# An expert layer on one core: where the final products stand, and the order of the loads of x and W

## The edit

All finals come behind unit 7, none within units 5 to 7. Of the two batches of x of a unit, the first is loaded ahead of the unit's R21 and the second behind it. gate_w is no longer padded (32 KB instead of 128 KB), and its product with A has A as the stationary operand, 16 matmuls of 8 columns, whose result needs no transpose and no sum of four parts. The ids are loaded behind unit 2, and the small table made of them on VectorE moves to unit 3. The two opening matmuls with zeros have half the columns.

```diff
-    window_final = {(5, "end"): 0, (6, "mid"): 1, (6, "end"): 2, (7, "mid"): 3, (7, "end"): 4}
...
-        final_banks = [ps_F] * INSIDE
         turn = [[ps_X, ps_Y], [ps_Z, ps_W], [ps_B, ps_L], ps_F]
-        final_banks += [turn[i % 4] for i in range(len(OUTSIDE))]
+        final_banks = [turn[f % 4] for f in range(len(finals))]
...
                 if BxT_duo(u) is not None:
-                    for d in range(DUO):
-                        load_x(BxT_duo(u) + d)
+                    load_x(BxT_duo(u))
                 load_W(u, R21)
-            for f in OUTSIDE[:-1]:
+                if BxT_duo(u) is not None:
+                    load_x(BxT_duo(u) + 1)
+                if u == FIRST_FAST:
+                    sp.dma_start(ids_sb[:], ids.rearrange("(a b) -> a b", a=1).to_broadcast([P, NB])).then_inc(ids_landed, DMA)
+            for f in range(len(finals) - 1):
                 sp.wait_ge(F_added, 2 * f + 2)
                 store(sp, f)
...
-                early = 4 if (u, "mid") in window_final else 2
+                early = 2
                 some_rows(u - 1, 0, early)
...
-                store_final(u - 1, "end")
...
-                store_final(u, "mid")
...
             sums_of_A()
             plain_parts(0)
-            slot_table()
             logits_table()
...
                 sum_T4(u)
-                add_window(u, "mid")
+                if u == ROUTE_FROM:
+                    slot_table()
                 if sums_duo(u) is not None:
                     route(sums_duo(u))
                 parts_C22_C12(u)
                 if u < LAST:
                     sum_T1(u + 1)
-                add_window(u, "end")
...
                 for k in range(K):
-                    n = k % QUADS
-                    part = nc.tensor.matmul(ps_F[0][n * Q:(n + 1) * Q, 0:P], gate_sb[:, k, :],
-                                            A_T[:, k, :, 0:FOUR, :].rearrange("p h a r -> p h (a r)"),
-                                            start=(k < QUADS), stop=(k >= K - QUADS), tile_position=(0, n * Q))
...
-            def AG_transpose():
-                pe.wait_ge(AG_T_copied, 1)
-                nc.tensor.transpose(ps_F[1][:, 0:P], AG_T[:], ident[:]).then_inc(AG_done, 1)
+                    for ah in range(2):
+                        part = nc.tensor.matmul(ps_F[1][ah * T:(ah + 1) * T, 0:E],
+                                                A_T[:, k, ah, 0:FOUR, :].rearrange("p a r -> p (a r)"), gate_sb[:, k, :],
+                                                start=(k == 0), stop=(k == K - 1), tile_position=(0, ah * T))
...
                 if g_duo(u) is not None:
                     g_transposes(g_duo(u))
-                window(u, "mid")
                 product_P6(u)
                 product_P7(u)
                 product_P5(u)
                 if BxT_duo(u) is not None:
                     BxT_product(BxT_duo(u))
-                window(u, "end")
                 if u == LAST:
                     g_transposes(LAST_DUO)
                 product_P4(u)
-            for f in OUTSIDE:
+            for f in range(len(finals)):
                 final(f)
```

More of the change, by code:

```diff
@@ L49, in adaln_ffn @@
     NA = E = NB
-    K = gate_w.shape[1] // Q
+    K = gate_w.shape[1] // NB
     HALF = K // 2
@@ L117, in adaln_ffn @@
     finals = [(b, 0) for b in range(NB)] + [(b, 1) for b in range(NB)]
-    window_final = {(5, "end"): 0, (6, "mid"): 1, (6, "end"): 2, (7, "mid"): 3, (7, "end"): 4}
-    INSIDE = len(window_final)
-    OUTSIDE = list(range(INSIDE, 2 * NB))
     def duo(d):
@@ L162, in adaln_ffn @@
         B_sb = sb("B_sb", [P, NA, C * R])
-        gate_sb = sb("gate_sb", [P, K, Q])
-        AG = sb("AG", [P, E])
-        AG_T = sb("AG_T", [P, P])
+        gate_sb = sb("gate_sb", [P, K, E])
         AG_own = sb("AG_own", [P, NA, E])
@@ L208, in adaln_ffn @@
         last_banks = final_banks[-1] + [final_banks[-4][0]]
-        LAST_BANK_HAD = OUTSIDE[-4]
-        zeros = C_sb[1][:, 0, :]
+        LAST_BANK_HAD = (len(finals) - 4)
+        zeros = C_sb[1][:, 0, 0:N]
         plain_banks = [[ps_Z, ps_W], [ps_X, ps_Y]]
@@ L232, in adaln_ffn @@
         folded = sem("folded")
-        AG_T_done = sem("AG_T_done")
-        AG_T_copied = sem("AG_T_copied")
         AG_done = sem("AG_done")
@@ L334, in _ @@
             sp.dma_start(gate_sb[:].rearrange("p k e -> p (k e)"), gate_w).then_inc(gate_landed, DMA)
-            sp.dma_start(ids_sb[:], ids.rearrange("(a b) -> a b", a=1).to_broadcast([P, NB])).then_inc(ids_landed, DMA)
             load_W(1, R21)
@@ L342, in _ @@
                 if BxT_duo(u) is not None:
-                    for d in range(DUO):
-                        load_x(BxT_duo(u) + d)
+                    load_x(BxT_duo(u))
                 load_W(u, R21)
-            for f in OUTSIDE[:-1]:
+                if BxT_duo(u) is not None:
[3 more added lines that the diff above has]
+            for f in range(len(finals) - 1):
                 sp.wait_ge(F_added, 2 * f + 2)
                 store(sp, f)
[L349 to L352, removed]
+            sp.wait_ge(F_added, 2 * (len(finals) - 1) + 1)
+            store(sp, (len(finals) - 1), 0, CB // 2)
+            sp.wait_ge(F_added, 2 * (len(finals) - 1) + 3)
+            store(sp, (len(finals) - 1), CB - 1, CB)
             sp.wait_ge(stored, (len(finals) + 2) * DMA)
@@ L465, in copy_GT @@
                 nc.scalar.copy(GT[:, b:b + DUO, :].rearrange("p b s -> p (b s)"), ps_B[:]).then_inc(GT_copied, DUO)
[L467 to L476, removed]
+            some_rows(0, 0, 8)
             for u in range(FIRST_FAST, UNITS):
                 copy_chain(u, "P1")
-                early = 4 if (u, "mid") in window_final else 2
+                early = 2
                 some_rows(u - 1, 0, early)
@@ L497, in _ @@
             copy_last_rows(act, nc.scalar.copy, rows_copied, rows_at(LAST - 1), 0, 0)
-            store_final(LAST, "end")
             copy_last_rows(act, nc.scalar.copy, rows_copied, rows_at(LAST - 1), 1, 0)
-            act.wait_ge(F_added, 2 * OUTSIDE[-1] + 2)
-            store(act, OUTSIDE[-1], CB // 2, CB - 1)
+            act.wait_ge(F_added, 2 * (len(finals) - 1) + 2)
+            store(act, (len(finals) - 1), CB // 2, CB - 1)
         @block.vector
@@ L546, in logits_table @@
                 dve.wait_ge(own_steps, 3)
[L547 to L550, removed]
+                dve.wait_ge(AG_done, 2)
+                table_step(nc.vector.tensor_tensor(AG_own[:], ps_F[1][:, 0:E].unsqueeze(1).to_broadcast([P, NA, E]),
                                                   own[:].unsqueeze(2).to_broadcast([P, NA, E]), ALU.mult))
@@ L613, in add @@
                     nc.vector.tensor_tensor(v, v, final_banks[f][j][:], ALU.add).then_inc(F_added, 1)
-            def add_window(u, window):
-                if (u, window) in window_final:
-                    add(window_final[u, window])
             def W_of(u, q):
@@ L705, in _ @@
                 copy_last_rows(dve, nc.vector.tensor_copy, last_rows, 0, ah, 1)
-            for f in OUTSIDE[:-1]:
+            for f in range(len(finals) - 1):
                 add(f)
-            b, blk = finals[OUTSIDE[-1]]
+            b, blk = finals[(len(finals) - 1)]
             for n, (begin, end) in enumerate(((0, 2), (2, 3), (3, CB))):
-                dve.wait_ge(F_done, 2 * OUTSIDE[-1] + n + 1)
+                dve.wait_ge(F_done, 2 * (len(finals) - 1) + n + 1)
                 v = x_keep[:, b, blk * CB + begin:blk * CB + end, :].rearrange("p c s -> p (c s)")
@@ L730, in plain_part @@
                 return nc.tensor.matmul(plain_banks[u][ah][e * T:(e + 1) * T, columns], lhs,
-                                        W_pair[:, at:at + columns.stop - columns.start], start=(u > 0 and n == 0 and k == 0),
+                                        W_pair[:, at:at + columns.stop - columns.start], start=(n == 0 and k == 0 and columns.start == 0),
                                         stop=(n == 3 and k == 1), tile_position=(0, e * T), skip_group_check=(u == 0))
@@ L851, in final @@
                     pe.wait_ge(part_made, part_at(LAST, "C21"))
-                if f == OUTSIDE[-1]:
+                if f == (len(finals) - 1):
                     pe.wait_ge(F_added, 2 * LAST_BANK_HAD + 2)
@@ L855, in final @@
                     acc = final_banks[f][cc // 2][:, (cc % 2) * S:(cc % 2 + 1) * S]
-                    if f == OUTSIDE[-1] and cc == CB - 1:
+                    if f == (len(finals) - 1) and cc == CB - 1:
                         acc = last_banks[2][:, 0:S]
@@ L859, in final @@
                                             start=True, stop=True)
-                    if cc % 2 or f == OUTSIDE[-1] and cc == CB - 2:
+                    if cc % 2 or f == (len(finals) - 1) and cc == CB - 2:
                         part.then_inc(F_done, 1)
@@ L864, in _ @@
             for acc in plain_banks[0]:
-                nc.tensor.matmul(acc[:], zeros[:, 0:P], zeros, start=True, stop=True)
```

(26 more changed lines are left out.)

## The computation

```python
# x (8, 256, 1024), A (8, 1024, 16), B (8, 16, 1024), gate_w (1024, 8), expert_w (8, 1024, 1024), ids (8,), all f32
Bx  = einsum('bni,bri->bnr', x, B[ids])            # rank 16
h   = einsum('bnr,bor->bno', Bx, A[ids])
logits = einsum('bsh,he->bse', h, gate_w)
top_vals, top_idx = top_k(logits, 2)
w_e = einsum('bsk,bske->bse', softmax(top_vals), one_hot(top_idx, 8))
out = einsum('bseo,bse->bso', einsum('bsh,eho->bseo', h, expert_w), w_e)
return x + out
```

## The kernel as it stood

| | |
|---|---|
| median of 3 runs | 160.41 us (160.21 to 160.58) |
| the profiled execution, its time | 160.16 us |
| its span in the trace | 158.4 us |
| TensorE (PE) busy | 149.9 us, 95% |
| VectorE (DVE) busy | 108.6 us, 69% |
| ScalarE (ACT) busy | 78.1 us, 49% |
| DMA, 40 to 60 us | 420 GB/s, granted clock of TensorE 0.91 |
| DMA, 60 to 80 us | 418 GB/s, granted clock 1.00 |
| DMA, 130 to 140 us | 105 GB/s, granted clock 1.00 |

### Profiler output for the unedited kernel

The page is one execution under the profiler, slowest core; times in us unless marked ns, Lnnn a source line. Parts: engine busy times, 40 slices in busy tenths (PEclk is TensorE's granted clock), DMA queues, the critical chain, the costliest instruction groups (busy, mean ns, idle before and its releaser), DMA issues.

```text
span 158.4 us, 2935 instructions
## 1 busy us (share of the span) xinstructions
PE 149.9 (95%) x1119; PEld 91.9 (58%) x1119; DVE 108.6 (69%) x214; ACT 78.1 (49%) x102; POOL 28.3 (18%) x47
## 2 busy tenths in 40 slices
PE   6999999999999299999999999999999999999990
PEld 2433333336666166566566757676566767788880
DVE  4022112077959842859999999699976999998781
ACT  0000058820788607945696687196543969910000
POOL 4000000000009200005400640047010121134310
PEclk9999999999999969999999999999999999999998
DMA  4999989999999999999999999963530303359776
GB/s 116 382 428 422 426 319 414 424 426 418 420 420 420 422 422 418 420 422 420 416 418 416 422 420 418 420 284 96 221 132 0 137 2 132 132 205 402 314 278 261
DMA packets 9661, 51.83 MB, mean 327 GB/s; under 512 B 1200, under 2 KB 1840, under 8 KB 4784
## 3 DMA queue, kind: packets, MB, share of 16 engines
q1 hardware_dynamic: 8496, 48.57, 75.0%
q10 hardware_dynamic: 1152, 3.08, 5.1%
HBM read 43.26 MB, written 8.39 MB: 326 GB/s over the span
## 4 chain that ended last, share of the span: by engine, by line
PE 77%; DMA 12%; DVE 4%; issue 2%; SPq 2%; DVEq 0%
PE ps_X L722 16%; DMA W_sb<-W_dram 12%; PE ps_W L722 11%; PE ps_F L858 8%; PE ps_Y L722 6%; PE ps_Z L722 5%; PE ps_B L813 5%; PE ps_X L730 5%; PE ps_Y L730 4%; DVE W_sb L626 3%; PE ps_Z L730 2%; PE ps_W L730 2%; PE ps_X L858 2%; PE ps_B L858 2%; PE ps_W L858 2%
## 5 line engine op out<-in xcount | busy, mean ns | idle before, releaser
L626 DVE TENSOR_TENSOR W_sb<-W_sb 128x2048 f32<-128x2048 f32 x24 | 55.0, 2292 | 7.5 <-PE ps_Z L722 4.3
L437 ACT COPY M_sb<-C_sb 16x1024 f32<-16x1024 f32 x28 | 29.2, 1044 | 0.5
L433 ACT COPY M_sb<-C_sb 32x1024 f32<-32x1024 f32 x28 | 29.2, 1043 | 0.5
L722 PE MATMUL ps_X<-W_sb,S 128*64 128x256 f32 x192 | 23.3, 385 | 0.0
L381 POOL COPY B_now<-B_sb 128x128 f32 x8 | 3.7, 465 | 87.9 <-DMA B_sb<-B_dram 44.2
L722 PEld LDWEIGHTS ps_X<-W_sb,S 128*64 128x64 f32 x192 | 13.7, 140 | 7.6 <-issue 1.4
L408 POOL COPY M_now<-M_sb 128x512 f32 x16 | 11.0, 692 | 33.4 <-PE ps_F L858 22.8
L722 PE MATMUL ps_Y<-W_sb,A_T 128*64 128x256 f32 x96 | 12.8, 415 | 2.8 <-DMA W_sb<-W_dram 2.8
L858 PE MATMUL ps_F<-GT,M_now 128*128 128x256 f32 x58 | 14.1, 384 | 0.0
L450 ACT COPY P_sb<-ps_X 128x256 f32<-128x256 f32 x6 | 2.2, 372 | 20.0 <-PE ps_X L722 20.0
L858 PEld LDWEIGHTS ps_F<-GT,M_now 128*128 128x128 f32 x58 | 10.6, 190 | 2.4 <-issue 1.2
(11 more groups left out here) (107 smaller groups left out, 181.2 us busy)
## 6 DMA issues: line engine op xcount, KB each, us to landing
W_sb<-W_dram SPq DMA_DIRECT2D x30, 1024.0 KB, 11.3
x_keep<-x_dram SPq DMA_DIRECT2D x8, 1024.0 KB, 14.3
out_dram<-x_keep SPq DMA_DIRECT2D x10, 512.0 KB, 2.9
out_dram<-x_keep ACTq DMA_DIRECT2D x5, 512.0 KB, 2.6
W_sb<-W_dram SPq DMA_DIRECT2D x3, 512.0 KB, 6.6
W_sb<-W_dram SPq DMA_DIRECT2D x2, 256.0 KB, 4.5
B_sb<-B_dram SPq DMA_DIRECT2D x1, 512.0 KB, 11.0
A_T<-A_dram ACTq DMA_DIRECT2D x2, 160.0 KB, 4.7
```

The source lines that it names most:

```text
L433: part = nc.scalar.copy(*whole_rows_from(1 - odd, u, range(2), j))
L437: part = nc.scalar.copy(*first_rows_from(odd, u, range(2), j))
L626: nc.vector.tensor_tensor(out, a, b, ALU.subtract).then_inc(W_sums, 1)
L722: return nc.tensor.matmul(acc[e * T:(e + 1) * T, 0:N], lhs[:, e:e + FOUR, :].rearrange("p a r -> p (a r)"), W_sb[buffer_of[u, q]][:, k, e, ...
```

## Timing with the edit

Run time went down by 1.1%.

The changed kernel takes 158.23 us (median, 157.87 to 158.46) against 160.31 us (159.52 to 160.58) for the kernel before beside it: ratio 0.989, 95% interval 0.985 to 0.993. The profiled execution took 158.03 us, with a span of 156.2 us, 2.2 us less than before.

What follows compares the result with a forecast made beforehand. TensorE's sum plus its waits was taken to set the end. Gain 4.6 - 0.9 - 0.2 - 1.5 = 2.0 us, the gate's tenths taken back by the reads: 158.2 us, 8 in 10 between 156.5 and 160.0 us.

Steps and rivals of the forecast that it cites:

- TensorE's only stop: Unit 3, P2 waiting for the last quarter of W: 2.84 us, to shrink to about 0.1 us.
- 1.5 us of routing on VectorE: Unit 7, last transposes: without the final between P3 and P6, TensorE waits 1.5 us for the routing's end.
- the six megabytes between them: Reads per unit from unit 3's P2 on: 15.0 us needed, against 14.1 us of TensorE work without slow clock.
- the new wait in unit 4: Unit 4: TensorE, abreast of the reads, waits 0.9 us anew.
- the 0.2 us of unit 5: Unit 5: TensorE, abreast of the reads, waits 0.2 us anew.
- 1.9 us of slow clock in unit 3: Unit 3, P2 and the next product: the clock should stay up, saving 1.9 us.
- 4.6 - 0.9 = 3.7: 4.6 us gained in unit 3 from the shorter wait and the clock staying up, less unit 4's 0.9 us wait.
- some tenths: Gate product: being smaller, it saves some tenths of a us, which the reads take back.
- At the 420 GB/s of this stretch: Loads ahead of unit 3's last quarter of W: with less queued, at this rate it lands 2.7 us earlier.
- the slower outcome: Clock falls 1.9 us each in units 4 and 7, final stores bunch by another microsecond: 161.2 us; slower 0.09.

## Looking back

### Why the prediction was right, and what in its sum was off

**The main cause.** The order of the loads makes the kernel faster; the rest of the change, taken together, does not. With the second batch of x moved behind the last quarter of W and all else as before, the kernel took 157.28 us against 160.02 (ratio 0.983); with that one edit taken out of the changed kernel it took 160.31 us, ratio 1.0006. The prediction said this: TensorE's only stop, 2.84 us in unit 3 for a quarter queued behind B and two batches of x, would nearly go, since the quarter would land 2.7 us earlier. In the changed kernel it was issued at 45.96 us and landed 5.7 us later, at 51.7 us instead of 54.3, so 2.6 us earlier, and P2 of unit 3 starts behind P1 without a wait, at 52.16 us instead of 54.34. The line of the changed kernel's loads for that one issue (KB, us from issue to landing):

```profile
W_sb<-W_dram SPq DMA_DIRECT2D x1, 1024.0 KB, 5.7
```

**The finals' move is no gain, and costs a wait.** The prediction said that sixteen finals take the same time before or behind the last unit, and that the one final missing before the last transposes of unit 7 uncovers 1.5 us of routing on VectorE. Measured: TensorE stops for 1.31 us, and the transposes behind the stop take 0.66 us of the path instead of 0.44, so 1.5 us in all. With one final put back at that place the kernel took 156.98 us, against 158.23 for the changed kernel, and the wait was gone. A small saving had not been seen: three of the five moved finals stood before P4 and took 1.92 us of the path each, the tail's 1.73 us, 0.6 us in all.

**The reads then set the pace, as predicted.** From P2 of unit 3 to P2 of unit 4 TensorE works 14.1 us and the six megabytes between them were put at 15.0 us. Four kernels give 14.9 us, wherever the stretch begins: 52.16 to 67.06 us in the changed kernel, 52.06 to 66.98 with the new order of loads alone, 54.29 to 69.19 with the order taken back, 51.81 to 66.71 with the opening matmuls at 512 columns again. So the new wait in unit 4 was to be 0.9 us and came to 0.62 us; of the 0.2 us of unit 5 less than 0.1 came.

**The clock, as predicted.** The prediction counted 1.9 us of slow clock in unit 3 as won, and 0.9 us given back in unit 4: 1.0 us net. From the start of P2 of unit 3 to the end of P2 of unit 4 the kernel before took 17.74 us (54.34 to 72.08) and the changed kernel 16.85 us (52.16 to 69.01): 0.9 us less. The kernel with the order taken back shows the same: its clock stayed up behind the stop, and it was 0.9 us ahead of the kernel before at the end of unit 4's P2 (71.14 against 72.08 us). At the end of TensorE's part of the path it was no longer ahead (153.79 against 153.72 us). So its 160.31 us are a balance: what the clock gave there, the wait of unit 7, less the saving on the finals, took back.

**What was mis-sized, and where luck came in.** The predicted time, 158.2 us, was met to a few hundredths, but by luck: two errors of 0.6 us made up for each other. TensorE's part of the path ends 2.05 us earlier (153.72 to 151.67), where 2.0 us had been predicted. Up to the end of P2 of unit 4 it won 3.1 us (72.08 to 69.01), where the prediction had 4.6 - 0.9 = 3.7; unit 7 lost 1.5 us as predicted; and the finals saved the 0.6 us that had been put at nothing.

- The 0.6 us that are missing up to unit 4 come in part from a delay that the prediction did not see: unit 2 started at 36.57 us instead of 35.74, so P2 of unit 3, whose quarter was there at 51.7 us, could start only 2.2 us earlier and not 2.7. The delay comes from the opening. With it halved, TensorE's matmuls stay at half speed longer: four of 512 columns took 1.71 us up to 10.3 us, and 0.86 us only from 11.3 us on, whereas before they took 0.86 us from 7.8 us on. The gate product then started 1.03 us later (28.47 against 27.44 us); from there to unit 2 the changed kernel was 0.2 us faster (8.17 against 8.37 us), so that the predicted "some tenths" of the smaller gate product are just there. With the opening at 512 columns again unit 2 started 1.08 us earlier than in the changed kernel, and P2 of unit 3 and of unit 4 0.35 us. Where the rest of the 0.6 us went is not shown.
- "At the 420 GB/s of this stretch" took the reads as never resting. In the changed kernel they moved 289 GB/s from 44 to 48 us, against 421 before. The quarter's load waits until VectorE has freed its buffer, at 45.96 us, and the batch of x behind it, which waits for nothing, can't be issued ahead of it; before, that batch was already queued. How long the reads rest hangs on when the buffer comes free: with the new order alone, and with the opening at 512 columns again, the load was issued at 44.9 us, and they moved 398 and 377 GB/s. The trace shows the issue times of the changed kernel's SyncE:

```profile
37.31 0.46 SPq L314 DMA_DIRECT2D x_keep<-x_dram  x1
45.96 0.33 SPq L306 DMA_DIRECT2D W_sb<-W_dram  x1
46.33 0.43 SPq L314 DMA_DIRECT2D x_keep<-x_dram  x1
```

  Between 37.8 and 46.0 us nothing is added to the queue, and it runs low. The Trainium skill, page "DMA: Bandwidth & Descriptors", section "Anatomy of one DMA — SWDGE (gpsimd) path", says that a semaphore wait takes place on the issuing sequencer before dispatch, and that the DMA engines don't wait themselves; the trace agrees for these loads, which SyncE issues: the batch of x goes out at 46.33 us, right behind the load that waited, and the engines were busy for 0.80 of that stretch and all of those before and behind.
- The price of the slower outcome, 161.2 us, does not follow from its own terms: 158.2 + 1.9 + 1.9 + 1.0 = 163.0 us. None of them shows: the mean granted clock was 0.995 to 1.0 in the four runs of the changed kernel, and from TensorE's last step on the path to the end of the span its profiled execution took 4.5 us, against 4.7 before.

### What to carry to other kernels

When a stretch's only stall is one late load, ask what lies ahead of it in its queue and can wait. A megabyte moved behind it is worth about its own transfer time, until the next stretch's reads set the pace: with that one edit the quarter landed at 52.0 us instead of 54.3, 2.3 us earlier, where a megabyte takes 2.5 us at 420 GB/s. But a load that waits for a buffer also holds up all that stands behind it in the same issue order, and the later the buffer comes free, the longer the reads run low. Before moving work out of a stretch in which it "costs the same anywhere", look at what it covers: here one 1.7 us product had hidden a 1.3 us wait on another engine, and putting back that one alone gave 156.98 us, against 158.23 for the change as made. And of a change made of several parts, time each part: here one edit brought the gain, and the rest none.

### What had not been expected of the hardware

- The clock fell behind the 2.84 us stop of the kernel before (granted clock 0.62 from 54 to 57 us and 0.81 from 57 to 60 us, so below full in part of each; 1.00 in the stretches before and behind; P2 took 3.35 us), but not behind a stop of 2.74 us in the changed kernel with both batches of x ahead of the quarter again (1.00 in the same stretches; 1.95 us). The windows of the kernel before, and then the first of the two in that other kernel:

```profile
54.00:57.00 3.00, 2.66 (x14) 1.56 (x16) 0.81 (x1) 0.06 (x1) 0.00 (x0) 0.62 1.00 418
57.00:60.00 3.00, 3.00 (x26) 1.92 (x24) 2.24 (x2) 0.23 (x1) 0.00 (x0) 0.81 1.02 426
...
54.00:57.00 3.00, 2.71 (x26) 1.85 (x28) 1.42 (x3) 0.11 (x1) 0.80 (x1) 1.00 1.01 421
```

  In 12 of 13 runs of before beside it the mean granted clock was 0.978 to 0.989, and below 0.99 in only 2 of the 10 of the other; a mean does not tell where in the run the clock was low. The Trainium skill, page "TensorE: Matmul & The Clock Gate", section "Part 1: The HAM clock gate", says that the throttled clock is the default and activity releases it; that the clock falls behind a stop in one kernel and mostly not in the other these runs do not explain.
- At the start the matmuls run at half speed while the granted clock of the profile reads 1.00: in the changed kernel four 512-column matmuls take 1.71 us at 8.55 us, and the stretch from 7 to 9 us shows 1.00. There the durations are the better clock. With the opening matmuls at 256 columns, full speed came at 11.3 us in two traces and at 9.5 us in a third; with 512 columns it was there at 6.7 to 7.6 us in three.
